# Plain stores in place of adds in DRAM, resident up weights, and three batches finished beside the last tiles

**Profile.** One profiled execution on the slowest core, in us unless ns is written; L12 is line 12 of the kernel. 1 busy time (PEld: TensorE's weight loads), 2 busy tenths in 40 slices (PEclk: granted clock), 3 DMA queues, 4 the chain that ended last, 5 costly groups with the idle time before them and its releaser, 6 DMA issues.

```text
span 827.4 us, 19775 instructions
## 1 busy us (share of the span) xinstructions
PE 750.9 (91%) x5787; PEld 432.6 (52%) x5788; DVE 477.8 (58%) x1466; ACT 465.5 (56%) x882; POOL 320.5 (39%) x445
## 2 busy tenths in 40 slices
PE   6898999999999999999999789999999999999930
PEld 3322333433333433333433224888999999999920
DVE  2565566687666787665687886356543333332334
ACT  2768667568658558668557674333434343434308
POOL 2132122042546041546141574235655443344435
PEclk9999999999999999999999999999999999999975
DMA  6002800010103010103010115477999888888758
GB/s 164 1 2 73 285 2 1 1 53 26 52 8 122 1 53 27 44 10 103 1 42 12 46 40 181 122 210 179 263 274 259 216 216 206 216 206 214 163 135 300
DMA packets 74253, 93.69 MB, mean 113 GB/s; under 512 B 9696, under 2 KB 53568, under 8 KB 74048
## 3 DMA queue, kind: packets, MB, share of 16 engines
q1 hardware_dynamic: 59488, 73.77, 28.6%
q0 software_dynamic: 13296, 17.83, 11.7%
q10 hardware_dynamic: 1392, 1.12, 0.5%
HBM read 65.30 MB, written 27.41 MB: 112 GB/s over the span
## 4 chain that ended last, share of the span: by engine, by line
PE 74%; DVE 9%; ACT 6%; issue 4%; POOL 3%; DMA 2%; SPq 1%; DVEq 0%; ACTq 0%; POOLq 0%
PE scores L699 16%; PE scores L784 14%; PE scores L795 14%; PE acc L719 11%; ACT p_sb L835 5%; PE misc L650 3%; PE scores L633 3%; DVE p_sb L1127 2%; PE misc L627 2%; PE scores L772 2%; PE misc L638 2%; PE misc L607 1%; DVE fst L1332 1%; POOL expert_in_scratch L1368 1%; PE misc L621 1%
## 5 line engine op out<-in xcount | busy, mean ns | idle before, releaser
L835 ACT ACTIVATE p_sb<-scores 128x1024 f32<-128x1024 f32 (+3 forms) x384 | 295.3, 816 | 143.8 <-PE scores L699 143.7
L1127 DVE TENSOR_SCALAR p_sb<-p_sb 128x1024 f32<-128x1024 f32 (+3 forms) x384 | 227.0, 604 | 109.0 <-ACT p_sb L835 105.6
L1349 POOL TENSOR_SCALAR_AFFINE_SELECT p_sb<-p_sb 128x256 f32<-128x256 f32 x256 | 111.8, 449 | 312.9 <-DVE p_sb L1127 312.9
L699 PE MATMUL scores<-heads 32*128 32x512 f32 (+3 forms) x1536 | 178.1, 532 | 22.3 <-ACT p_sb L835 19.4
L1401 POOL DMA_INDIRECT x_scratch<-x_in,dest x71 | 110.3, 1553 | 149.6 <-DMA x_scratch<-x_in,dest 68.7
L936 ACT ACTIVATE x_t<-scores,b_t 128x128 f32<-128x128 f32 x284 | 81.0, 368 | 147.8 <-PE scores L784 132.2
L719 PE MATMUL acc<-p_sb,v_aug 128*17 128x512 f32 (+3 forms) x1536 | 161.0, 491 | 0.0
L784 PE MATMUL scores<-x_t,w_sb 128*128 128x128 f32 x1136 | 138.6, 275 | 0.4 <-ACT x_t L927 0.4
L795 PE MATMUL scores<-w_sb,x_t 128*128 x568 | 134.5, 380 | 0.2 <-ACT x_t L936 0.2
L784 PEld LDWEIGHTS scores<-x_t,w_sb 128*128 128x128 f32 x1136 | 132.5, 192 | 0.7 <-ACT x_t L927 0.6
L1280 DVE TENSOR_TENSOR x_t<-scores,b_sb 128x256 f32<-128x256 f32 x71 | 30.2, 425 | 152.5 <-PE scores L795 119.1
(11 more groups left out here) (168 smaller groups left out, 549.6 us busy)
## 6 DMA issues: line engine op xcount, KB each, us to landing
w_sb<-in_L_ffn_W_dram SPq DMA_DIRECT2D x79, 512.0 KB, 7.5
kr<-expert_in_scratch SPq DMA_DIRECT2D x36, 130.0 KB
latent<-expert_in_scratch SPq DMA_DIRECT2D x35, 130.0 KB
x_scratch<-z SPq DMA_DIRECT2D x4, 1024.0 KB, 4.5
p_sb<-x_scratch SPq DMA_DIRECT2D x8, 512.0 KB, 7.7
out_dram<-p_sb SPq DMA_DIRECT2D x8, 512.0 KB, 3.2
x_in<-in_L_attn_x_dram SPq DMA_DIRECT2D x12, 256.0 KB, 3.4
z<-in_L_attn_x_dram SPq DMA_DIRECT2D x3, 1024.0 KB, 5.4
```

The costliest lines, as they stand in the source:

```text
L699: mm = nc.tensor.matmul(scores[:, SCORES_AT[b, u + j // 2] % S_SLOTS, j % 2, o:CHUNK], heads[rows, g % 2, 1, kt * P:(kt + 1) * P], heads[r ...
L835: nc.scalar.activation(p_sb[:, u % P_SLOTS, :, o:CHUNK], scores[:, SCORES_AT[b, u] % S_SLOTS, :, o:CHUNK], ACT.Exp, scale=SCALE).then_inc( ...
L1127: nc.vector.tensor_scalar(pp, pp, EXP_LO, EXP_HI, ALU.max, ALU.min).then_inc(s_clip, 1)
L1349: nc.gpsimd.affine_select(out=pp, in_=pp, compare_op=ALU.is_ge, fill=0.0, base=0, pattern=[[0, 2], [1, P]], channel_multiplier=-1).then_in ...
```

**Old kernel.**

- profiled execution, its time: 829.1 us
- its span: 827.4 us
- TensorE busy: 750.9 us (91%)
- VectorE, ScalarE, GpSimd busy: 58%, 56%, 39%
- mean granted TensorE clock: 0.981
- GpSimd indirect add, L1401, x71: mean 1553 ns
- GpSimd mask on 128x256, L1349: mean 449 ns
- VectorE tensor-tensor on 128x256 from PSUM, L1280: mean 425 ns
- up weight loads, x79, 512 KB each: 7.5 us to landing
- output stores, x8, 512 KB each: 3.2 us to landing

**Task.**

```python
def reference(x, W_DQ, ..., W_O, Wg, W1, b1, W2, b2):     # x: (4, 1024, 256), float32
    x = layernorm(x + attention(x, W_DQ, ..., W_O))       # 16 heads, causal, low-rank q and kv, rope on 8 of 24 dims
    xm = x.reshape(-1, 256)                               # 4096 tokens
    probs = softmax(xm @ Wg)                              # 8 experts
    p, i = top_k(probs, 2)
    # every token goes to 2 experts e, with weight p:
    #   y += p * (relu(xm @ W1[e] + b1[e]) @ W2[e] + b2[e])     # hidden 512
    return layernorm(x + y.reshape(x.shape))
```

**Change tried.** Every token gets two plain stores instead of two adds. x1 is produced at half its size (the variance is multiplied by 4 before the power; gate and up weights are doubled to make up for it); each expert tile adds the half-size rows to its weighed output and stores them by an indirect DMA to one of two scratches (`y_d`), first or second choice, so the sum of the two is the whole residual. The store of x1 and the guards are gone. The up weights of all 8 experts are loaded into SBUF during the last batch of attention, in places whose contents are no longer read, and for each tile VectorE and ScalarE copy one half each, doubled, into one of three slots. The second plan lists what is left of the first three batches before the tiles with rows of the last one, so that their rows are complete after tile 54 (`THIRD` = 55). The output is then made in 16 pieces of 256 tokens: twelve of them are loaded (two loads of 256 KB each), summed on GpSimd, normalized and scaled beside tiles 55 to 70, and four after the last tile, summed on VectorE. Loops over tiles are written out, row slots go from 4 to 6.

```diff
-W1_SLOTS = 4
-R_SLOTS = 4
...
+PIECE, PIECES = 2, TOKENS // (2 * P)
+OLD_PIECES, RING, GROUP = 3 * (TOKENS // (2 * P)) // 4, 8, 3
+LOADS_AT = {THIRD + 7: range(0, 4), THIRD + 8: range(4, 8), THIRD + 11: range(8, OLD_PIECES)}
+def for_pieces(first):
+    at = {}
+    for i in range(OLD_PIECES):
+        at.setdefault(THIRD + first + 2 * (i // GROUP) + (i % GROUP > 0), []).append(i)
+    return at
+SUMS_AT, STATS_AT = for_pieces(3), for_pieces(4)
+RSTDS_AT = {THIRD + 6 + 2 * k: k for k in range(OLD_PIECES // GROUP)}
+SHIFTS_AT = {THIRD + 8 + 2 * k: k for k in range(OLD_PIECES // GROUP)}
+OUT_AT = {THIRD + 9 + i: i for i in range(MOE_TILES - THIRD - 9)}
+LAST_BEHIND = OLD_PIECES - 2
+W1_COPIES_AT = (3 * 24 + 16, 3 * 24 + 18)
...
-        x1_d = dbg[0] if dbg else nc.dram_tensor("x1_scratch", (DUMMY + TOKENS, D), F32).ap()
-        xs_d = dbg[1] if dbg else nc.dram_tensor("expert_in_scratch", (SPARE + P, ROW), F32).ap()
+        y_d = nc.dram_tensor("expert_out_scratch", (2 * ROWS_OUT, D), F32).ap()
+        xs_d = nc.dram_tensor("expert_in_scratch", (SPARE + P, ROW), F32).ap()
...
+        w1_all = homes[:, 0:4 * HOME].rearrange("p (e k) -> p e k", e=E)[:, :, 0:DT * HID]
...
+        pieces_in = [y_d[k * ROWS_OUT + DUMMY:(k + 1) * ROWS_OUT, :].rearrange("(i p t) d -> i p t d", p=P, t=PIECE)
+                     for k in range(2)]
+        out_pieces = out.rearrange("b (i p t) d -> (b i) p t d", p=P, t=PIECE)
...
-                    if late:
-                        sp.wait_ge(s_x1, 8 * b)
-                        sp.nop(nofuse=True)
-                        sp.dma_start(x1_batch[b - 1], z[:, (b - 1) % 2, :, 0:D]).then_inc(s_x1st, 16)
...
+                def load_up(e):
+                    sp.nop(nofuse=True)
+                    sp.dma_start(w1_all[:, e].rearrange("p (t n) -> p t n", t=DT), w1_experts[e]).then_inc(s_w1, 16)
+                sp.wait_ge(ready["c_t"], 2 * B)
+                sp.wait_ge(ready["kr"], 3 * (B - 1) + 1)
+                load_up(2)
+                load_up(3)
+                sp.wait_ge(s_pv, (B - 1) * (NU // 2))
+                load_up(0)
+                load_up(1)
+                sp.wait_ge(taken["proj"], 16 * B)
+                sp.wait_ge(taken["kr"], 3 * B)
+                sp.wait_ge(ready["v"], 4 * B)
+                load_up(6)
+                load_up(7)
                 def load_rows(n, slot, first=False):
                     row = sp.value_load(table[0:1, READ, bass.ds(n, 1)], min_val=0, max_val=SPARE)
                     if not first:
                         sp.wait_ge(s_xsT_ps, n - R_SLOTS + 1)
-                        sp.wait_ge(c_dest, 3 * n - 3 * (R_SLOTS - 1))
+                        sp.wait_ge(s_gate, n - R_SLOTS + 1)
                     sp.nop(nofuse=True)
                     sp.dma_start(xs[slot], xs_d[bass.ds(row, P), :]).then_inc(s_xs[slot], 16)
...
+                sp.wait_ge(s_qk, (B - 1) * NU + 3 * PER_G)
+                load_up(4)
+                load_up(5)
                 sp.wait_ge(tables_ready, 1)
                 sp.wait_ge(s_scat, 256 * (B - 1))
-                load_rows(0, 0, True)
-                load_up(0, 0, True)
-                load_rows(1, 1, True)
-                for n in range(1, W1_SLOTS):
-                    load_up(n, n, True)
-                for n in range(2, R_SLOTS):
+                for n in range(R_SLOTS):
                     load_rows(n, n, True)
-                for n in range(4, SP_LOOP):
...
+                def piece_in(i):
+                    if i >= RING:
+                        sp.wait_ge(s_sum, i - RING + 1)
+                        sp.nop(nofuse=True)
+                    sp.dma_start(total[:, i], pieces_in[0][i]).then_inc(s_in[i], 16)
+                    sp.dma_start(others[i % RING], pieces_in[1][i]).then_inc(s_in[i], 16)
+                def piece_out(i):
+                    sp.wait_ge(s_o, PIECE * (i + 1))
+                    sp.nop(nofuse=True)
+                    sp.dma_start(out_pieces[i], total[:, i]).then_inc(s_ost, 16)
+                def all_stored(tiles):
+                    for slot in range(Y_SLOTS):
+                        sp.wait_ge(s_yst[slot], 16 * len(range(slot, tiles, Y_SLOTS)))
+                    sp.nop(nofuse=True)
+                for n in range(R_SLOTS, MOE_TILES):
                     if n == SECOND:
-                        second_part()
+                        sp.wait_ge(tables_ready, 2)
+                        sp.wait_ge(tails_zero, 16 * E)
+                        sp.wait_ge(s_spare, 16)
+                        sp.wait_ge(s_scat, 256 * B)
                     load_rows(n, n % R_SLOTS)
-                    load_up(n, n % W1_SLOTS)
...
+                    if n in LOADS_AT:
+                        if n == THIRD + 7:
+                            all_stored(THIRD)
+                        for i in LOADS_AT[n]:
+                            piece_in(i)
+                for i in range(LAST_BEHIND):
+                    piece_out(i)
+                all_stored(MOE_TILES)
+                for i in range(OLD_PIECES, PIECES):
+                    piece_in(i)
+                for i in range(LAST_BEHIND, PIECES):
+                    piece_out(i)
+                sp.wait_ge(s_ost, PIECES * 16)
                 sp.wait_ge(s_w, 16 * WEIGHT_LOADS)
-                sp.wait_ge(s_x1st, 16 * B)
...
-                    pe.wait_ge(s_w1[held], 16 * loads)
+                    for half in range(DT):
+                        pe.wait_ge(s_copied[half], n + 1)
...
+                def up_copy(n):
+                    if n == 0:
+                        act.wait_ge(s_w1, 16 * E)
+                        act.wait_ge(tables_ready, 1)
+                    if n == SECOND:
+                        act.wait_ge(tables_ready, 2)
+                    if n >= W1_SLOTS:
+                        act.wait_ge(s_h_ps, n - W1_SLOTS + 1)
+                    e = act.value_load(table[0:1, EXPERT, bass.ds(n, 1)], min_val=0, max_val=E - 1)
+                    nc.scalar.mul(w1_sb[:, n % W1_SLOTS, 1].unsqueeze(1), w1_all[:, bass.ds(e, 1), HID:2 * HID], 2.0
+                                  ).then_inc(s_copied[1], 1)
...
+                        if b == B - 1 and u in W1_COPIES_AT:
+                            up_copy(W1_COPIES_AT.index(u))
...
-                def turn(n, k):
-                    static = isinstance(n, int)
-                    if not static or n + 1 < MOE_TILES:
-                        rows_out(n + 1, (k + 1) % 2, static and n < 1)
-                    relu_out(n, k % 2, static and n < 2)
+                def piece_done(i):
+                    act.wait_ge(s_shift, i // GROUP + 1 if i < OLD_PIECES else OLD_PIECES // GROUP + i - OLD_PIECES + 1)
+                    for t in range(PIECE):
+                        nc.scalar.activation(total[:, i, t, :], total[:, i, t, :], ACT.Identity,
+                                             bias=shift[:, i, t, :], scale=frs[:, i, t, :]).then_inc(s_o, 1)
+                def turn(n):
+                    if n + 1 < MOE_TILES:
+                        rows_out(n + 1, (n + 1) % 2, n < 1)
+                    if n + 2 < MOE_TILES:
+                        up_copy(n + 2)
+                    relu_out(n, n % 2, n < 2)
+                    if n in OUT_AT:
+                        piece_done(OUT_AT[n])
...
+                for i in range(len(OUT_AT), PIECES):
+                    piece_done(i)
...
+                def up_copy(n):
+                    if n == 0:
+                        dve.wait_ge(s_w1, 16 * E)
+                        dve.wait_ge(tables_ready, 1)
+                    if n == SECOND:
+                        dve.wait_ge(tables_ready, 2)
+                    if n >= W1_SLOTS:
+                        dve.wait_ge(s_h_ps, n - W1_SLOTS + 1)
+                    e = dve.value_load(table[0:1, EXPERT, bass.ds(n, 1)], min_val=0, max_val=E - 1)
+                    nc.vector.tensor_scalar(w1_sb[:, n % W1_SLOTS, 0].unsqueeze(1), w1_all[:, bass.ds(e, 1), 0:HID],
+                                            2.0, None, ALU.mult).then_inc(s_copied[0], 1)
...
-                def destinations(n, held, loads):
-                    row = xs[held]
-                    dve.wait_ge(s_xs[held], 16 * loads)
-                    nc.vector.tensor_tensor(mine[:, held % 2], row[:, D + 1:D + 2],
-                                            tile_expert[:, bass.ds(n, 1)], ALU.is_equal).then_inc(c_dest, 1)
-                    dve.wait_ge(c_dest, 3 * n + 1)
-                    nc.vector.scalar_tensor_tensor(row_gate[:, bass.ds(n, 1)], mine[:, held % 2], row[:, D + 3:D + 4],
+                def destinations(n):
+                    row, slot = xs[n % R_SLOTS], n % Y_SLOTS
+                    dve.wait_ge(s_xs[n % R_SLOTS], 16 * (n // R_SLOTS + 1))
+                    nc.vector.tensor_tensor(mine[:, n % 2], row[:, D + 1:D + 2],
+                                            tile_expert[:, n:n + 1], ALU.is_equal).then_inc(c_dest, 1)
```

(140 more changed lines are left out.)

327 lines of the change are left out of this document (134 added, 193 removed).

**Estimate beforehand.** The prediction took TensorE to set the expert stage's pace, with the end also on the path: 829.9 - 10.7 (end) - 2 (second tile's rows) + 2 (copies, shared turns) = 819.2 us, 8 in 10 between 813.5 and 826.

**Effect.** The kernel needs nearly the same time, 0.5% more.

The changed kernel takes 834.62 us (median of 18 runs, 832.62 to 840.28) against 830.10 us of the kernel before on the same chips (18 runs): ratio 1.005, 95% interval 1.0031 to 1.0068. It is slower by half a per cent; forecast were 819 us. The profiled execution took 834.05 us, its span is 832.2 us (827.4 before).

The account below looks back on a forecast made before the run.

Parts of the forecast that it names:

- TensorE sets the pace in the steady turns: Expert stage: TensorE's turn stays 3.73 us; relieving queues and GpSimd, where the chain shows no waiting, gives the steady turns nothing.
- The end, 10.7 us earlier: After the last store's issue: only four of sixteen output pieces remain, taking 21.9 us, so the end comes at 816.7.
- The second tile's rows, 2 us credited: Start of the expert stage: rows 1.38 us late behind four up-weight loads; resident weights were credited with 2 us.
- 2 us charged for copies and shared turns: ScalarE's copies, two inside attention, and last tiles' turns shared by VectorE, GpSimd and row loads with pieces: 2 us lost.
- The strongest way to the other side: Last 16 turns: GpSimd and row loads behind pieces' loads fall behind, 0.9 us each, 14 us: 833; slower overall given 0.07.

**Why the prediction was wrong.**

The forecast was 819 us; measured were 834.62. The main cause: in the last eight turns of the tile loop the kernel lost 12.1 us, because VectorE, which copies half of the up weights for each tile, was held up by the sums of finished pieces on GpSimd. With these sums left out the kernel took 825.5 us, with GpSimd as long busy on tiny powers in their place 824.76. Those two, which leave a part of the output uncomputed, are faster than the kernel before the change (830 to 832 us); the full change is slower.

**TensorE sets the pace in the steady turns, and relieving the DMA queues gives them nothing: right.** From tile 12 to tile 62 the changed kernel kept 3.73 us a turn (0.16 us lost in all), though the DMA engines fell from 7 to 9 tenths busy to 2 to 4.

**The end, 10.7 us earlier: right in mechanism, a little small.** From the last store's issue to the end of the span 32.6 us became 19.7, 12.9 less. The store landed in 2.41 us instead of the 3.80 that stood for an add in DRAM. A sum on VectorE took 0.69 us, not 0.85, but VectorE also waited for loads, and its work on the last four pieces took 8.5 us instead of the 7.8 forecast. What followed it took 5.3 us instead of 6.4.

**The second tile's rows, 2 us credited: wrong.** The wait of 1.38 us was misread: it was for the third tile's rows, which TensorE transposes ahead of the second tile's up product. It went, but the first tile began 1.78 us later, and the second tile started 0.18 us later than before. About half of the 1.78 us was there before ScalarE's two copies of up weights inside attention: its softmax ran 0.93 us late ahead of them (495.81 us against 494.88) and 1.41 behind them (505.98 against 504.57). Where the 0.93 came from was not tested.

**2 us charged for copies and shared turns: this step failed.** It came to 16.8 us in two places.

The first is the 12.1 us. The forecast set GpSimd's and VectorE's work side by side as if the two engines ran apart. They did not: a VectorE instruction of 0.22 us took 3.15 us and ended 0.03 us after two sums of 1.27 us each on GpSimd. TensorE started 0.1 us after the copy that stood behind it on VectorE. What suffers was told apart with added sums in the middle of the loop, where no piece is at work: an add of two operands in SBUF went from 485 ns to between 1360 and 2390, one with an operand in PSUM stayed at 424. (A copy with one operand in SBUF was held once in twelve, 3473 ns instead of 428.) The Trainium skill says the same in "SBUF — State Buffer", section "Who interferes with whom": a VectorE instruction with two SBUF inputs contends with a GpSimd instruction that reads SBUF, the ports that they share are locked by one of them at a time, and the order of issue decides which one waits. The traces agree for the wide sums, with the 1360 to 2390 ns beside the 424. They differ for a GpSimd power over 6 elements, 1.36 us long: it reads SBUF too and held nothing up (the instruction of 0.22 us took at most 0.27 in that run).

Nor would VectorE have had room otherwise. Without the sums its turns there took 4.49 us against TensorE's 3.73, 2.6 of the 12.1 us remained, and with the sums moved onto VectorE the kernel took 837.25 us. The forecast had counted TensorE's 3.73 us as the turn and never added up VectorE's instructions against it.

The second is 4.7 us beside the last batch's router, where the forecast charged nothing: of the copies it named only ScalarE's. In each turn VectorE loads the expert's number into a register ahead of its copy and idles 0.56 us. TensorE therefore idled 2.12 us for the router instead of 1.26, and in the next 3 us its granted clock was 0.60: one up product took 3.19 us instead of 1.95. Cutting the copies of tiles 3 to 13 to one column changed nothing (835.31 us); taking VectorE's from a fixed place without the register load gave the whole 4.7 us back (830.29 us). So the register load is the main cause of the longer wait; when such a wait makes the clock fall is not settled, for in one run the clock stayed up at one of the two places after the same 2.31 us.

**The strongest way to the other side, 833 us with GpSimd and row loads falling behind: the time was near, the mechanism wrong.** With GpSimd busier still, on tiny powers, and the same loads, the kernel took 824.76 us. That the forecast's rival came within 1.6 us of the measured time is luck.

**What to carry to other kernels.**

Work that is moved beside a loop has to fit the turn on every engine, register loads and waits of the in-order queue included; add them up per engine and turn, not by busy shares over the kernel. Wide elementwise work on GpSimd (sums of 128x512 here) is not free while VectorE reads pairs of operands from SBUF: count its length as VectorE's time too. It may help if an engine that feeds TensorE each turn does so ahead of what can wait; no run here tried it.

**What the runs showed of the hardware that was not expected.**

- The length of a held-up VectorE instruction appears as busy time of that instruction (0.22 us became 3.15), not as a wait: from 757 to 790 us VectorE was busy 28.83 us with 75 instructions beside the sums, and 23.28 us with 102 beside the powers.
- TensorE's granted clock fell after it had been idle 2.12 us before tile 6 and 2.31 us before tile 10 (0.60 and 0.52 as means of 3 us), and stayed at 1.00 where it had idled 1.26 and 2.04 us (before the change) or 1.45 and 2.15 us (copies without the register load). But in the run with more sums it stayed at 1.00 after 2.31 us before tile 10, so the length of the idle time does not decide alone. The fall cost more than the 0.86 us of added idle time: 1.24 us on the one up product of tile 6.
- An indirect store of 128 rows without the add took GpSimd 0.98 us to issue instead of 1.55 (means of 71), and the last one landed in 2.41 us instead of 3.80.
